# Graph attention: masking a row of 2048 scores in one VectorE instruction instead of two

### What is the reference?

```python
N, IN, H, C = (2048, 128, 4, 32)
...
def _transformer_conv(x, adj, Wq, bq, Wk, bk, Wv, bv, Ws, bs, Wb):
    n = x.shape[0]
    q = (x @ Wq + bq).reshape(n, H, C)
    k = (x @ Wk + bk).reshape(n, H, C)
    v = (x @ Wv + bv).reshape(n, H, C)
    attn = jnp.einsum('nhc,mhc->hnm', q, k) / np.float32(np.sqrt(C))
    mask = adj == 0.0
    neg = jnp.where(mask[None], -jnp.inf, attn)
    m = jnp.max(neg, axis=-1, keepdims=True)
    ...
    e = jnp.where(mask[None], 0.0, jnp.exp(neg - jnp.where(all_inf, 0.0, m)))
    denom = jnp.sum(e, axis=-1, keepdims=True)
    alpha = e / jnp.where(denom == 0.0, 1.0, denom)
    out = jnp.einsum('hnm,mhc->hnc', alpha, v)
    ...
    x_r = x @ Ws + bs
    beta = jax.nn.sigmoid(jnp.concatenate([out, x_r, out - x_r], axis=-1) @ Wb)
    return beta * x_r + (1.0 - beta) * out
```

### Which lines change?

One VectorE instruction reads all four banks of scores, adds the penalties, and takes the minimum over the 2048 elements of each row. The four matmuls of scores raise one semaphore together, and those of the next step wait for the whole mask. The counts in the other engines' waits follow.

```diff
             def scores(i):
                 t, h = divmod(i, H)
-                for a in range(2):
-                    if i >= 1:
-                        pe.wait_ge(s_mask, 2 * (i - 1) + a + 1)
-                    for j in range(2):
-                        ins = pe.matmul(psum[:, 2 * a + j, :], qs[:, h, PT * t:PT * t + PT],
-                                        ks[:, h, 1024 * a + BANK * j:1024 * a + BANK * j + BANK], start=True, stop=True)
-                    ins.then_inc(s_scp, 1)
+                if i >= 1:
+                    pe.wait_ge(s_mask, i)
+                for q in range(NQ):
+                    ins = pe.matmul(psum[:, q, :], qs[:, h, PT * t:PT * t + PT], ks[:, h, BANK * q:BANK * q + BANK],
+                                    start=True, stop=True)
+                ins.then_inc(s_scp, 1)
...
                 if i >= MASKS:
                     ve.wait_ge(s_etp, NQ * (i - MASKS + 1))
-                for a in range(2):
-                    ve.wait_ge(s_scp, 2 * i + a + 1)
-                    ve.tensor_tensor_reduce(masked[:, i % MASKS, 1024 * a:1024 * a + 1024], flat[:, 1024 * a:1024 * a + 1024],
-                                            pen_in[:, t % 2, 1024 * a:1024 * a + 1024], 1.0,
-                                            row_min[:, i % 4, 0:1] if a else CEILING, ALU.add, ALU.min,
-                                            row_min[:, i % 4, a:a + 1]).then_inc(s_mask, 1)
-                    if a == 0:
-                        ve.wait_ge(s_mask, 2 * i + 1)
+                ve.wait_ge(s_scp, i + 1)
+                ve.tensor_tensor_reduce(masked[:, i % MASKS, :], flat[:, 0:N], pen_in[:, t % 2, :], 1.0, CEILING,
+                                        ALU.add, ALU.min, row_min[:, i % 4, 1:2]).then_inc(s_mask, 1)
...
-                    ac.wait_ge(s_mask, 2 * i + 2)
+                    ac.wait_ge(s_mask, i + 1)
                     ac.activation(masked[:, i % MASKS, :], masked[:, i % MASKS, :], ACT.Exp, scale=-1.0,
                                   bias=row_min[:, i % 4, 1:2], accum_out=den[:, t, h:h + 1]).then_inc(s_exp, 1)
```

More of the change, by code:

```diff
@@ L303, in graph_network @@
         s_pin, s_pst = [sem(f"penalty_adj{i}") for i in range(2)], [sem(f"penalties_stored{i}") for i in range(2)]
-        s_bias, s_pen, s_scp, s_mask, s_exp = sem("attention_biases"), sem("penalty"), sem("scores"), sem("masked_half"), sem("exp_done")
+        s_bias, s_pen, s_scp, s_mask, s_exp = sem("attention_biases"), sem("penalty"), sem("scores"), sem("masked_row"), sem("exp_done")
         s_etp, s_etA, s_etV = sem("probs_turned"), sem("turned_by_scalar"), sem("turned_by_vector")
@@ L431, in _ @@
                 if t >= 2:
-                    sp.wait_ge(s_mask, 2 * H * (t - 1))
+                    sp.wait_ge(s_mask, H * (t - 1))
                 sp.dma_start(pen_in[:, t % 2, :], penalties[t * PT:(t + 1) * PT, :]).then_inc(s_adj2[t % 2], 16)
```

### What does the profiler show before the change?

The page is one execution under the profiler, slowest core; times in us unless marked ns, Lnnn a source line. Parts: engine busy times, 40 slices in busy tenths (PEclk is TensorE's granted clock), DMA queues, the critical chain, the costliest instruction groups (busy, mean ns, idle before and its releaser), DMA issues.

```text
span 1050.8 us, 15639 instructions
## 1 busy us (share of the span) xinstructions
PE 867.9 (83%) x5550; PEld 599.0 (57%) x5551; DVE 623.5 (59%) x2280; ACT 539.6 (51%) x962; POOL 230.3 (22%) x302
## 2 busy tenths in 40 slices
PE   6566766746756679999999989995989999999995
PEld 5455655645755345544444444443767777777774
DVE  6989899879734561110111140134588898989895
ACT  4877777646624350000000022224688888888885
POOL 1777667777760200000000000030000000000000
PEclk9656675655658789999999999996989999999998
DMA  5444344523220315323332300010001010010101
GB/s 178 131 133 133 88 129 129 111 72 92 50 71 21 72 48 173 102 84 115 120 100 81 120 21 23 0 40 1 1 21 42 22 42 30 33 42 22 42 2 41
DMA packets 31663, 72.87 MB, mean 69 GB/s; under 512 B 7008, under 2 KB 14688, under 8 KB 29408
## 3 DMA queue, kind: packets, MB, share of 16 engines
q1 hardware_dynamic: 24528, 56.64, 16.7%
q0 software_dynamic: 7056, 15.22, 6.4%
HBM read 61.35 MB, written 10.49 MB: 68 GB/s over the span
## 4 chain that ended last, share of the span: by engine, by line
PE 59%; DVE 17%; ACT 9%; issue 8%; POOL 4%; DMA 2%; SPq 0%; DVEq 0%; ACTq 0%; POOLq 0%
PE psum L799 20%; PE psum L933 7%; PE psum L813 5%; POOL pool_high L473 4%; PE psum L944 4%; PE psum L623 3%; PE psum L921 3%; DVE masked_scores L1434 2%; ACT masked_scores L1754 2%; DVE pool_low L1094 2%; DVE pool_low L1069 2%; PE psum L571 2%; PE psum L765 2%; ACT diag L1584 1%; DVE pool_low L1063 1%
## 5 line engine op out<-in xcount | busy, mean ns | idle before, releaser
L473 POOL DMA_INDIRECT pool_high<-d_rows_dram,column x216 | 209.6, 970 | 95.8 <-issue 61.3
L799 PE MATMUL psum<-adjT,pool_low 128*128 128x512 f32 x384 | 166.3, 592 | 0.0
L933 PE MATMUL psum<-ident,masked_scores 128*128 128x128 f32 x1024 | 134.0, 280 | 9.5 <-ACT pool_low L1750 3.4
L623 PE MATMUL psum<-diag,pool_high 128*128 128x128 f32 x324 | 75.9, 415 | 73.7 <-ACT pool_high L1588 57.5
L1754 ACT ACTIVATE masked_scores<-masked_scores,pool_high 128x2048 f32<-128x2048 f32 x64 | 128.8, 2013 | 14.9 <-DVE pool_high L1434 14.9
L933 PEld LDWEIGHTS psum<-ident,masked_scores 128*128 128x128 f32 x1024 | 112.3, 141 | 30.2 <-issue 6.4
L799 PEld LDWEIGHTS psum<-adjT,pool_low 128*128 128x128 f32 x384 | 72.3, 190 | 87.5 <-issue 87.5
L623 PEld LDWEIGHTS psum<-diag,pool_high 128*128 128x128 f32 x324 | 67.1, 308 | 81.8 <-ACT pool_high L1588 44.3
L1645 ACT ACTIVATE pool_low<-psum 128x512 f32<-128x512 f32 x24 | 13.9, 592 | 173.9 <-PE psum L758 173.9
L1355 DVE SCALAR_TENSOR_TENSOR pool_low<-psum,pool_low 128x512 f32<-128x512 f32 x12 | 8.3, 691 | 157.2 <-PE psum L799 157.2
L921 PE MATMUL psum<-k_stack,q_stack 128*128 128x512 f32 x256 | 84.2, 433 | 8.1 <-DVE pool_high L1434 7.2
(11 more groups left out here) (291 smaller groups left out, 1557.3 us busy)
## 6 DMA issues: line engine op xcount, KB each, us to landing
pool_high<-in_adj_dram SPq DMA_DIRECT2D x16, 1024.0 KB, 5.3
pool_high<-in_adj_dram SPq DMA_DIRECT2D x32, 512.0 KB, 5.2
penalties_in<-penalties_dram SPq DMA_DIRECT2D x16, 512.0 KB, 3.3
penalties_dram<-penalties_low SPq DMA_DIRECT2D x16, 256.0 KB, 2.3
penalties_dram<-penalties_high SPq DMA_DIRECT2D x16, 256.0 KB, 4.9
pool_high<-d_rows_dram,column POOLq DMA_INDIRECT x216
d_rows_dram<-adjT SPq DMA_DIRECT2D x4, 256.0 KB, 2.8
out_dram<-pool_low SPq DMA_DIRECT2D x4, 256.0 KB, 2.8
```

The source lines that it names most:

```text
L473: gp.indirect_dma_start(out=gath[:, u % RING, j, :], out_offset=None, in_=d_rows, in_offset=bass.IndirectOffsetOnAxis(ap=column_for(n)[:, ...
L623: ins = pe.matmul(psum[:, 2 + n % 2, 0:PT], rows, scale, start=first, stop=last, skip_group_check=True)
L799: ins = pe.matmul(psum[:, 4 + n % 2, :], term_rows[k - 1][:, m, :], adjT[:, m, BANK * q:BANK * q + BANK], start=m == 0, stop=m == NT - 1)
L933: ins = pe.transpose(psum[:, 4 + n % 3, PT * j:PT * j + PT], masked[:, i % MASKS, PT * m:PT * m + PT], eye)
```

### How long did it take before?

| | |
|---|---|
| median of 3 runs | 1052.6 us (1052.46 to 1053.83) |
| the profiled execution | 1052.53 us, span 1050.8 us |
| TensorE matmul busy | 867.9 us, 83% of the span |
| VectorE busy | 623.5 us, 59% |
| ScalarE busy | 539.6 us, 51% |
| mask, first halves (line 1434) | 64 instructions, 78.2 us, mean 1222 ns |
| mask, second halves (line 1434) | 64 instructions, 82.2 us, mean 1284 ns |
| scores (line 921) | 256 matmuls, 84.2 us |
| transposes of the probabilities (line 933) | 1024 matmuls, 134.0 us |

### What was predicted before the run?

The prediction took TensorE to bound the attention loop; 0.52 us saved less 0.44 exposed gave 0.08 us per tile, 1.3 us over 16 tiles, less a few tenths at the first step: 1051.5 us, range 1048.8 to 1054.0.

### What happened to the run time?

Change in run time: +0.38%.

The changed kernel takes 1057.1 us (median of 5 runs, 1054.68 to 1058.77) against 1052.6 us (5 runs, 1052.16 to 1054.07): ratio 1.0038, 95% interval 1.002 to 1.0055, that is 2 to 6 us slower. The profiled execution of it has a span of 1053.0 us (before: 1050.8). That pair of spans hides part of the difference, because the code ahead of the attention, which is the same, happened to be 1.6 us quicker in the second: the attention's first scores start at 759.40 us instead of 760.98. From the first scores to the end of the span it is 1050.8 - 760.98 = 289.8 us before and 1053.0 - 759.40 = 293.6 us after. The attention has become 3.8 us longer.

A forecast was written before the change was run, and what follows sets the result against it.

The forecast's parts named there:

- Each mask becomes 0.26 us shorter.: VectorE's mask in the attention loop: one whole row with its read takes 2.30 us instead of 2.56 for two halves.
- Two masks per tile lie on TensorE's path: Second pair of scores waits for the mask at two places per tile: 0.52 us gained, 0.44 us of scores newly exposed.
- Behind the first mask the longer scores hide, barely: Scores after the first of a tile's two waiting masks: hidden under the copy and small VectorE work before the next mask.
- The forecast gain of 0.08 us per tile: Net per tile of the attention loop: 0.08 us faster, 1.3 us over 16 tiles.
- In most steps nothing changes, because VectorE has slack.: Most attention steps: mask starts perhaps 0.2 us later, ends about the same time, inside VectorE's 0.98 us idle before the copy.
- Less a few tenths at the first step.: First step of the attention: a loss of a few tenths of a us, taken off the 1.3 us gain.
- TensorE's clock was put at nothing.: TensorE in the attention: the forecast held no term for a change of its clock.
- The rival for a slower kernel: Each tile: row saves only about 0.1 us a mask, scores exposed behind both; 10.9 us lost, 1063.5 us; slower had chance 0.15.

### Why was the prediction wrong?

The forecast was 1051.5 us, no change, with 1048.8 to 1054.0 as the range. The measured median is 1057.1 us, 0.38% slower (interval 0.2 to 0.55%). **The main cause: in the first steps of the attention TensorE has nothing to do but scores, so waiting for the whole mask puts scores and mask one behind the other. It waits 2.53 and 2.39 us for the first two masks, and the first transposes start 10.03 us after the first scores instead of 7.23.** With halves put back in the first 8 of 64 steps alone, and whole rows in the rest, the kernel took 1052.8 us, against 1052.7 us for the kernel before in the same series. With whole rows in the first 3 steps alone it took 1056.3 us.

- *Each mask becomes 0.26 us shorter.* Right. The row runs from 811.14 to the end of its read at 813.44, 2.30 us as estimated, against 2.56 us for two halves. The instruction's mean is 2291 ns, against 1222 ns for the first half. The Trainium skill, page "VectorE: DVE Perf Modes", section "The TRN2 errata — SBUF-src ops pay a fixed extra latency per instruction", gives (N+151)/0.96 ns for an fp32 `tensor_tensor` add of N elements a row, which is 2291 ns at 2048. The trace agrees with its mean of 2291 ns, though the instruction here also takes the minimum and reads one operand from PSUM.
- *Two masks per tile lie on TensorE's path, 0.52 us of masks are saved there, and 0.44 us of scores come onto the path behind the second.* Right in kind, and the sizes were 0.48 us gained and 0.47 us lost per tile. Behind the first mask the longer scores hide, barely, as forecast: they end 0.14 us before the next mask starts. The forecast gain of 0.08 us per tile is not there: the period of a tile is 17.15 us in both kernels.
- *In most steps nothing changes, because VectorE has slack.* Right for the steps with values: the idle time before the copy went from 0.98 to 0.88 us.
- *"Less a few tenths at the first step."* This is the term that failed: it measured 3.8 us (from the first scores to the end of the span 293.6 us instead of 289.8). The sum was taken from one tile in the middle of the loop, and the entrance was put at a few tenths, at one step, without a row for it. But three steps of scores pass there before the first transposes, and for four more steps there are no products with the values yet, so TensorE has too little other work to fill a whole mask. In the first stretch 2.80 us are lost. In the second a step went from 3.44 to 3.70 us, 0.83 us in all, and about 0.2 us are lost behind it.
- *TensorE's clock was put at nothing.* While TensorE waits at the entrance its granted clock falls to 0.50 (1.2 of 2.4 GHz), and four matmuls of scores take 2.08 us instead of 1.16. The kernel before falls to that level too, but runs six matmuls of scores at it where the changed kernel runs eight, and while one half is masked it can run the other. With further matmuls that keep TensorE at work during the first two whole masks, the clock stayed at 1.00 from 764 to 772 us and the attention took 291.6 us instead of 293.6: 2.0 of the 3.8 us go away without the low clock, and 1.8 us above the kernel before remain although the clock is full, from the order of scores and mask. How the two would compare with both at the full clock is open, since the kernel before loses time to the low clock too. The Trainium skill, page "TensorE: Matmul & The Clock Gate", section "Part 1: The HAM clock gate", says that "the default state is throttled, and activity releases the throttle". The trace agrees: the clock falls to 0.50 within the idle 2.53 us, and is 1.00 again from 772 us on, with the transposes running.
- *The rival for a slower kernel was a loss in each tile: little saved per mask, and scores exposed behind both masks (1063.5 us).* It did not happen, and the kernel became slower by another way than the one to which the forecast gave its chance: with 56 whole rows behind 8 halved ones the attention takes 289.9 us against 289.8.

### What carries over to other kernels?

Before two overlapped halves are merged into one instruction, walk the pipeline's entrance as well as its steady state: while later stages have no work yet, the overlap between the first two stages is the only one there is. Here the steady loop, 17.15 us per tile either way, said nothing about the 3.8 us lost at the entrance. The longer wait cost twice there: the wait itself, and then, at the lower clock, 2.08 us for four matmuls that take 1.16 us at the full one. And with the entrance mended by halves in the first 8 steps the merge still gained nothing (1052.8 us against 1052.7).

### What did the runs show of the hardware that was not expected?

Nine matmuls of 128x512 behind each of the first two steps' scores, whose results nobody reads, made the attention of the changed kernel 2.0 us shorter (291.6 instead of 293.6), since TensorE kept its full clock: the 16 first transposes took 2.23 us instead of 3.15.

The same code ahead of the attention took between 759.40 and 762.51 us in the five profiled executions, 3 us of spread. The five runs of the changed kernel show spans of 1053.0, 1054.9, 1055.4, 1056.1 and 1057.1 us at mean granted clocks of 0.865, 0.859, 0.854, 0.856 and 0.853: the shortest span has the highest clock, the longest the lowest. Where in the earlier stages it arises was not followed up; it is as large as the effect, so the stretch from the first scores on told more than the spans.
